# The round trip of the weight scales moved behind the last spills, and one weight scaling moved one block later

**Profiler page.** The page is one execution under the profiler, slowest core; times in us unless marked ns, Lnnn a source line. Parts: engine busy times, 40 slices in busy tenths (PEclk is TensorE's granted clock), DMA queues, the critical chain, the costliest instruction groups (busy, mean ns, idle before and its releaser), DMA issues.

```text
span 336.7 us, 4687 instructions
## 1 busy us (share of the span) xinstructions
PE 328.4 (98%) x1554; PEld 187.2 (56%) x1554; DVE 272.5 (81%) x582; ACT 171.9 (51%) x270; POOL 31.4 (9%) x32
## 2 busy tenths in 40 slices
PE   6999999999999999999999999989999999999996
PEld 6888888888685444444444444434444444444444
DVE  1559998997827899999999999976568586595996
ACT  2423875568412999960200000059957859559800
POOL 1006334553200000000000000000000000000000
DMA  7959999999670186879997120049973599856416
GB/s 221 271 169 251 230 212 234 272 283 252 170 220 0 63 358 247 331 63 416 362 313 249 36 88 1 2 144 400 417 288 125 182 417 423 346 180 201 185 64 249
DMA packets 48481, 75.21 MB, mean 223 GB/s; under 512 B 18744, under 2 KB 31312, under 8 KB 43728
## 3 DMA queue, kind: packets, MB, share of 16 engines
q1 hardware_dynamic: 48272, 74.72, 71.1%
q10 hardware_dynamic: 192, 0.28, 0.5%
HBM read 45.63 MB, written 25.17 MB: 210 GB/s over the span
## 4 chain that ended last, share of the span: by engine, by line
PE 90%; DVE 7%; DMA 2%; issue 0%; SPq 0%; DVEq 0%
PE bank L512 29%; PE bank L469 26%; PE bank L369 26%; PE bank L533 4%; DVE hidden L794 4%; DMA x_in<-in_x_dram 2%; PE bank L484 2%; PE bank L364 1%; DVE wmax L674 1%; PE bank L479 1%; PE bank L436 1%; DVE steps L858 0%; PE bank L455 0%; PE bank L360 0%; DVE steps L752 0%
## 5 line engine op out<-in xcount | busy, mean ns | idle before, releaser
L469 PE MATMUL bank<-pool_r,w_t 128*128 (+1 forms) x480 | 104.1, 379 | 0.5 <-DVE hidden L794 0.4
L794 DVE TENSOR_SCALAR_CACHE_REDUCE hidden<-bank,qb,hmax 128x512 f32<-128x512 f32 x128 | 96.0, 812 | 2.6 <-PE bank L484 1.3
L608 ACT ACTIVATE steps<-hidden,s_quant 128x512 int16 (+1 forms) x124 | 76.8, 707 | 21.2 <-DVE w_t L825 11.2
L469 PEld LDWEIGHTS bank<-pool_r,w_t 128*128 128x128 bf16 x480 | 46.8, 98 | 57.6 <-DVE hidden L794 1.8
L512 PE MATMUL bank<-w_t 128*128 128x512 bf16 x256 | 56.2, 379 | 0.9 <-DVE w_t L860 0.9
L369 PE MATMUL bank<-x_hi,cw_hi 128*128 128x512 f32 x128 | 48.7, 396 | 0.0
L369 PE MATMUL bank<-x_lo,cw_hi 128*128 128x512 f32 x128 | 48.5, 390 | 0.0
L369 PE MATMUL bank<-x_hi,cw_lo 128*128 128x512 f32 x128 | 48.4, 389 | 0.0
L512 PEld LDWEIGHTS bank<-w_t 128*128 128x128 bf16 x256 | 24.8, 98 | 31.8 <-DVE w_t L860 1.5
L512 PE MATMUL bank<-w_t,pool_q 128*128 128x512 bf16 x192 | 41.9, 379 | 0.0
L349 POOL TENSOR_TENSOR x_lo<-hidden,x_hi 128x512 fp32r<-128x512 f32 x24 | 30.3, 1296 | 54.3 <-ACT x_hi L542 54.3
(11 more groups left out here) (102 smaller groups left out, 265.3 us busy)
## 6 DMA issues: line engine op xcount, KB each, us to landing
hidden_spill<-hidden SPq DMA_DIRECT2D x16, 1024.0 KB, 5.2
hidden<-hidden_spill SPq DMA_DIRECT2D x16, 1024.0 KB, 7.8
pool_q<-in_L_ffn_w_dram SPq DMA_DIRECT2D x8, 1024.0 KB, 7.1
pool_r<-in_x_dram SPq DMA_DIRECT2D x8, 1024.0 KB, 5.8
x_in<-in_x_dram SPq DMA_DIRECT2D x28, 256.0 KB, 5.5
out_dram<-pool_r SPq DMA_DIRECT2D x7, 1024.0 KB, 4.5
pool_r<-in_L_cond_W_dram SPq DMA_DIRECT2D x2, 1024.0 KB, 11.1
x_in<-in_x_dram SPq DMA_DIRECT2D x1, 1024.0 KB, 9.2
```

What stands on the lines that cost most here:

```text
L469: mm = pe.matmul(bank[ft % BANKS][:, :], w1_t[:, ft, k, :], act_q[:, bass.ds(n * (KD * TB) + k * TB, TB)], start=(k == 0), stop=(k == KD - 1))
L608: ins = act.activation(steps[:, q % 2, f, :], hidden[:, bass.ds(slot * HB + ft * TB, TB)], ACT.Copy, scale=s_quant[:, ft:ft + 1])
L794: dve.tensor_scalar(hidden[:, bass.ds(slot * HB + ft * TB, TB)], bank[ft % BANKS][:, :], qb1[:, ft:ft + 1], hmax[:, ft:ft + 1], ALU.add, A ...
```

**Timings so far.**

| what | us |
|---|---|
| median of three runs | 338.39 (337.3 to 338.56) |
| the profiled execution's own time | 338.56 |
| its span | 336.7 |
| TensorE matmul, busy | 328.4 (98%) |
| VectorE, busy | 272.5 (81%) |
| ScalarE, busy | 171.9 (51%) |
| matmuls of the first product (line 469) | 104.1 |
| VectorE taking its tiles (line 794), 128 of them | 96.0 |

**Reference program.**

```python
relation = relu(concat(x, mean(x), hidden) @ W + b)
def quant_linear(x, w, b):
    xq, s_in = quant_act_uint8(x)               # one scale for the whole tensor
    wq, s_w = quant_weight_int8_perchannel(w)   # one scale per output row
    bq = quant_bias_int32(b, s_in, s_w)         # round(b / (s_in * s_w)) * (s_in * s_w)
    return einsum('btd,fd->btf', xq, wq) + bq
h = relu(quant_linear(relation, w1, b1))
out = x + quant_linear(h, w2, b2)
```

**Change tried.** Three things are moved. On SyncE the write of the scales `sw2` to DRAM and their broadcast back leave the loop over the four spilled blocks (they were after the spills of block 1 and block 2) and follow it, behind the spills of block 3 and the transpose of chunk 7. On VectorE the scaling of chunk 7 goes from after block 1 to after block 2. The scratch tile `b2_tmp` of the reciprocal takes another part of `steps`, which holds the late chunks' bfloat16 values until they are transposed; so VectorE now waits for all transposes ahead of the reciprocal, and no longer at the end of the stage.

```diff
-        b2_tmp = steps[:, 0, 2:4, :].bitcast(F32).rearrange("p a b -> p (a b)")
+        b2_tmp = steps[:, 1, 0:2, :].bitcast(F32).rearrange("p a b -> p (a b)")
...
-                if n == 1:
-                    sp.wait_ge(sw_ready, NB)
-                    sp.dma_start(s2_row.rearrange("(c p) -> p c", p=P), sw2[:, :], allow_slow_non_contiguous=True
-                                 ).then_inc(s2_out, 16)
-                if n == 2:
-                    sp.wait_ge(s2_out, 16)
-                    sp.dma_start(s2_b[:, :], s2_row.partition_broadcast(P)).then_inc(s2_landed, 16)
                 if n >= 2:
                     turn_w(EARLY + n - 2)
+            sp.wait_ge(sw_ready, NB)
+            sp.dma_start(s2_row.rearrange("(c p) -> p c", p=P), sw2[:, :], allow_slow_non_contiguous=True
+                         ).then_inc(s2_out, 16)
+            sp.wait_ge(s2_out, 16)
+            sp.dma_start(s2_b[:, :], s2_row.partition_broadcast(P)).then_inc(s2_landed, 16)
...
                 take_h(slot, slot, None)
-                if slot < NB - EARLY:
-                    scale_w(EARLY + slot)
+                if slot % 2 == 0:
+                    scale_w(EARLY + slot // 2)
 
             for slot in range(SLOTS):
                 if slot == 1:
                     dve.wait_ge(b2_landed, 16)
                     dve.wait_ge(s2_landed, 16)
-                    dve.wait_ge(w_bf_ready, NB)
+                    for par in range(2):
+                        dve.wait_ge(w_turned[par], 16 * NB // 2)
                     step(dve.reciprocal(b2_tmp, s2_b[:, :]))
                     step(dve.tensor_tensor(b2_b[:, :], b2_b[:, :], b2_tmp, ALU.mult))
                 take_h(SLOTS + slot, slot, (spilled[slot % 2], 16 + 16 * FQ * (slot // 2 + 1)))
 
-            for par in range(2):
-                dve.wait_ge(w_turned[par], 16 * NB // 2)
             dve.wait_ge(h_taken, BANKS + FT * NB)
```

**Predicted.** The prediction took the tensor engine as the bound of what follows the stall. It added 12 us of idle time to 338.4 us and took off 1 us for the scaling: 349.4 us, given as 349.5 us, range 345 to 354.5.

**After the run.** Slower: a run takes 2.5% more time than it did.

The changed kernel takes 346.33 us (345.74 to 346.62), the kernel before 337.85 us (336.99 to 338.56) beside it. The ratio is 1.025, with a 95% interval of 1.0218 to 1.0283: 8.5 us slower.

The account below looks back on a forecast made before the run.

Parts of the forecast that it names:

- The direction and the mechanism: First product: late scales hold VectorE at the reciprocal, TensorE fills eight banks, then stalls unrecovered; chance 0.92 of slower by over 0.5%.
- When the round trip starts: SyncE queue: scales' write waits behind the last weight transpose, whose issue takes 9.22 us, so it starts near 175 us.
- The length of the round trip: Write lands in 10.4 us, broadcast back in 3.6 to 8.8 us; scales land between 189 and 194 us, near 191 us.
- The other side of the forecast: Small write lands in 2 us on the quiet queue, block ends near 185 us, banks hide nearly all; about 338 us.
- The idle time: TensorE stalls at about 184 us and goes on at about 196 us: 12 us, wholly on the path.
- The part that the banks hid: TensorE can fill eight PSUM banks, 8 x 0.87 = 7 us, before it stalls.
- The clock: A clock drop in TensorE's idle stretch, shown by no row, could add to the time; no size given.
- The gain of the later scaling: Last weight chunk's scaling moves to where eight banks hide it; 1 us credited of 2.21 us of reduction on the chain.

**Why the prediction came out right, and where its steps were off.**

The measured cause, first: the loss is one wait. The 512 scales of the second weight matrix, written to DRAM and read back, arrive at 184.6 us, 8.7 us after VectorE asks for them at 175.9 us. With VectorE standing still, TensorE fills its eight PSUM banks and stops for 7.7 us, and it then runs its next matmuls at half clock. With only the reader moved one block later, and every DMA left where the change put it, the kernel took 336.75 us instead of 346.33 us; with the write made of 128 runs of 16 bytes instead of 512 values of 4 (a test only, as it permutes the scales), so that it landed in 3.4 us instead of 10.3 us, it took 337.28 us.

**The direction and the mechanism held.** The prediction was that the late round trip would make VectorE wait at the start of block 5, that the eight banks would carry TensorE some 7 us further (6.1 us measured), and that TensorE, as the bound of what follows, could not win the rest back. It gave 349.5 us, range 345 to 354.5; the time is 346.33 us.

**When the round trip starts: mis-sized.** It was put at 175 us, because the last transpose took 9.22 us to issue before. It started at 169.03 us, as that transpose began 2.1 us sooner and took 4.79 us. The 9.22 us belonged to a crowded queue. With the round trip late and the scaling at its old place, the transpose took 6.29 us; with the round trip put back among the spills and transposes it took 9.13 us. So of the 4.4 us some 2.9 came with the moved round trip and 1.5 with the moved scaling. In these four kernels the spill just ahead of the transpose took 4.4, 5.9, 9.7 and 13.2 us to land, beside issues of 4.79, 6.29, 9.22 and 9.13 us; that both grow together is seen, and that one causes the other is not shown. The change took load off the round trip's neighbours as well as making it late, and the prediction counted only the second.

**The length of the round trip: right.** The write was put at 10.4 us and the broadcast between 3.6 and 8.8 us, near 16 us in all; measured were 10.3 and 5.3 us, 15.6 us. The closeness for the write is in part luck, as the same write took 11.9, 12.7 and 13.3 us in three other kernels. The other side of the forecast, that it would land in 2 us on a quiet queue, fell: all packets had been moved by about 171 us and the landing came at 179.3 us. The Trainium skill, "DMA: Bandwidth & Descriptors", section "Anatomy of one DMA — SWDGE (gpsimd) path", says of DMAs issued by GpSimd that the semaphore fires only when the last byte is confirmed, and that this "can cause a surprisingly long delay especially when the write target is HBM". This DMA was issued by SyncE; its trace has such a tail too, 8 us of 10.3. That the tail is no fixed price is shown by the coarser write, which landed in 3.4 us in all. The scales came at 184.6 us, where 189 to 194 us had been forecast.

**The idle time: too long, by that start.** 12 us were forecast and 7.7 us measured. VectorE was to wait 13 us, from 177.8 to about 191 us, and waited 8.7 us, from 175.9 to 184.6 us; that is nearly the whole difference. The part that the banks hid was sized well: VectorE took no tile for 12.8 us (8.7 us of waiting and 4.1 us of the reciprocal and the product), and TensorE stood for 7.7 us of them, so 5 us were hidden. The forecast had 17 us without a tile and 12 us of standing. (Its stall at about 184 us should have read 184.8 us by its own terms, 177.8 + 7, a slip of under 1 us.)

**The wait for the transposes: left out.** The change also made VectorE wait for all transposes ahead of the reciprocal, and the prediction gave that no price and no reason. Here it cost nothing, as the last one had landed at 170.7 us. With the round trip put back into the loop it was this wait that ended last, VectorE stood for 3.8 us, and the kernel took 340.83 us, though the scales, which landed at 177.8 us, would have held VectorE for half of that.

**The clock: left out of the sum.** The prediction named a clock drop and charged nothing. It cost 2.5 us: after the stall the granted clock was 0.50 (1.2 GHz), and 12 matmuls took 0.427 us each instead of 0.216 us. The Trainium skill, "TensorE: Matmul & The Clock Gate", section "What's actually happening", states two states, 1.2 GHz idle and 2.4 GHz busy; the trace agrees, with 0.50 and 1.00. This error and that of the idle time have opposite signs, so that the sum was nearer than its terms, and that is luck.

**The gain of the later scaling: 1 us forecast.** The profiles give 0.5 us up to the stall, and the kernel with the later scaling and without the stall is 0.6 us under the one before. Beside the late round trip the scaling's place was worth more than that: with it put back after block 1, the kernel took 350.61 us, 4.3 us more. Some 3 us of this is the same stall grown longer (TensorE's longest wait went from 7.7 to 10.6 us), since the round trip then started and landed later. That coupling was not in the prediction.

**What to carry to other kernels.**

Judge a small transfer by when its reader asks for it: find the row of the reader, add up issue, landing, second issue and second landing, and compare; buffers ahead of the bounding engine pay only for the part they hold (here some 5 us), and a long stall beyond them can cost clock too (2.5 us here after 7.7 us). Look at every wait that a change moves, also at those that end early today. A duration taken from a crowded queue is a property of the crowd: when the change takes one member away, its neighbours' durations need a new estimate. When a few hundred scattered values cost 10 us, look at their layout in memory as well as at their place in the queue.

**What the runs showed of the hardware.**

- A 2 KB write to DRAM of 512 single 4-byte values took 10.3 us to land, and 11.9, 12.7 and 13.3 us in other runs; as 128 runs of 16 bytes it took 3.4 us. The Trainium skill, "DMA: Bandwidth & Descriptors", section "Specifications", has 512 B as the smallest transfer at line rate, with a read-modify-write below it. Both layouts lie below it; what separates them here is the number and the length of the pieces, which the run changed together.
- After a write of 512 single values the DMA engines can have nothing left to move for some 8 us before it lands (a DMA share of 0.00 from 175 to 180 us, with the landing at 179.3 us).
- Such a write slows others on the same queue. Between spills and transposes, the spills took 14.1 us to land in the median, against 4.4 us in the same stretch of the changed kernel, and the transpose issued just ahead of it 16.4 us, against 7.3 us.
- The issue of the same DMA transpose took from 4.79 to 9.22 us, longer where the spills ahead of it landed late.
- After an idle time of 2.7 us TensorE's granted clock was still 1.00 in the profiled execution; after 7.7 us, in another kernel, it was 0.50, and the matmuls then came every 0.427 us instead of every 0.216 us.
